# One transformer layer on eight cores: who normalises the probabilities, where the low parts of the weights lie, how the down weights are loaded

## Chip, cores, metric

The kernel runs on the 8 cores of one Trainium2 chip, in one launch. The metric is the device time of the slowest core in microseconds. Engines: PE (TensorE, with PEld for its weight loads), DVE (VectorE), ACT (ScalarE), POOL (GpSimd), SP (SyncE, which issues all transfers).

## What is computed

Two blocks on x of shape 2 x 512 x 512 (batch, tokens, channels). Both normalise first, and both add to x.

```
h = layernorm(x)
q, k, v = h @ ((codes - 8) * scales)         # 4-bit codes as int32; scales per 128 rows and column
q, k = rope(q), rope(k)                      # 32 query heads, 8 groups of keys and values, 128 wide
p = softmax(q @ k.T * 128**-0.5 + causal)    # per head, in fp32
x = x + (p @ v) @ ((o_codes - 8) * o_scales)
n = layernorm(x); n = n / sqrt(mean(n*n) + 1e-5) * ln_w
x = x + (silu(n @ gate.T) * (n @ up.T)) @ down.T     # 1792 wide
```

## The kernel before

Four cores share a batch; each owns 128 of its 512 query tokens (every fourth), and computes the keys and values of all 512. The attention goes group by group, g = 0 to 7: per group K, Q and V are projected, each in four products (one per 128 input channels, written `project.K0@g` to `project.V3@g`). x is split in an fp16 high and low part, so each product is two passes over the codes. ACT evicts the first product of a projection with its scale (`scaled`), DVE adds the other three (`summed`, lines 719 and 723). Four PSUM banks serve the products of group 0 and two those of the later groups, so PE runs ahead of the evictions by that much. The scores of the four heads of a group are computed for four tiles n = 0 to 3 of tokens, tile n against 128(n+1) keys (`scores`), then masked (DVE), `exp` (ACT, with the sum), `recip` (DVE), `normed` (POOL, line 446), transposed by PE (`turn`), copied by ACT (`copy_pt`), multiplied with v (`values`), copied (`copy_o`) and multiplied with the O weights (`out`), which DVE makes from codes and scales (`weigh`, line 748). There are three buffers of probabilities, used in turn.

`load.K@g` is one transfer of the codes of K for group g; the codes have two slots, even and odd g, so `load.K@2` waits until `convert.K@0` is done, and `load.O@g` until `weigh.3@(g-2)`. The transfers are issued by SP in one order (SP_STEPS), with its waits in that order, in one hardware queue. `convert` (POOL, some on ACT, lines 401 and 403) makes fp16 of the codes. `cosine`, `sine`, `rope_sum` and `swap` make the rotation. `center_x.2` normalises the third tile of x on POOL, the others on DVE.

After the attention come the second normalisation (`y.stats`, `y.center`, `y.var`, `y.root`, `y.rstd`, `z`) and 12 units of the feed-forward part: gate and up in four chunks each (512, 512, 512 and 256 columns) and down in four blocks. Units 0 and 1 are multiplied in fp32 as a whole. Each of the others is split into a high part (`split_hi`, line 476, ACT or DVE) and a low part (`split_lo`, line 484, DVE), and multiplied in three passes (line 1044). High and low parts have three buffers each, which lie over tensors of the attention and are therefore free only when those are done; a fourth unit waits for the first to be multiplied (`hi_free`, `lo_free`, lines 367 and 377). `silu` (ACT) and `gated` (DVE) give h, which PE transposes (`turn_h`). The down weights are loaded over the code buffers by one transfer of 3.5 MB (line 552), once all codes are used.

The order of work on every engine is written out by hand in five lists (SP_STEPS, POOL_STEPS, ACT_STEPS, DVE_STEPS, PE_STEPS, from line 91); each engine works through its list in order, and each step waits by semaphores for what it needs. A word such as `masked.2@7` is step masked of tile 2 in group 7.

Of the kernel before, what the change touches and what calls it, by code (L numbers as in the profile page):

```python
# [96 lines left out]
POOL_STEPS = in_order("""  # L97
    center_x.2@0 convert.K@0 convert.Q@0 convert.V@0 cosine.K@0 sine.K@0 convert.K@1 rope_sum.K@0 cosine.Q@0
    convert.Q@1 convert.Q@2 convert.K@2 cosine.K@1 normed.0@0 sine.K@1 rope_sum.K@1 cosine.Q@1 normed.1@0 cosine.K@2
    normed.2@0 normed.3@0 convert.Q@3 cosine.Q@2 normed.0@1 convert.K@3 normed.1@1 normed.2@1 sine.K@2 rope_sum.K@2  # L100
    normed.3@1 convert.K@4 convert.Q@4 convert.K@5 sine.K@3 cosine.Q@3 normed.0@2 cosine.K@3 rope_sum.K@3 normed.1@2
    cosine.K@4 normed.2@2 normed.3@2 cosine.Q@4 convert.K@6 convert.Q@5 sine.K@4 normed.0@3 normed.2@3 rope_sum.K@4
    normed.1@3 cosine.K@5 normed.3@3 sine.K@5 convert.Q@6 normed.0@4 convert.K@7 cosine.Q@5 normed.1@4 rope_sum.K@5
    normed.2@4 normed.3@4 sine.K@6 convert.Q@7 cosine.Q@6 cosine.K@6 normed.0@5 normed.1@5 normed.2@5 rope_sum.K@6
    normed.3@5 cosine.K@7 sine.K@7 rope_sum.K@7 normed.0@6 normed.1@6 normed.2@6 cosine.Q@7 normed.3@6 normed.0@7
    normed.1@7 normed.2@7 normed.3@7""")
ACT_STEPS = in_order("""
    root_x.0@0 root_x.1@0 x_hi.0@0 root_x.2@0 root_x.3@0 x_hi.1@0 x_hi.2@0 x_hi.3@0 scaled.K0@0 scaled.Q0@0 swap.K@0
    scaled.V0@0 swap.Q@0 scaled.K0@1 scaled.Q0@1 exp.0@0 convert.V@1 swap.K@1 exp.1@0 scaled.V0@1 swap.Q@1 copy_v@0
    exp.2@0 convert.V@2 scaled.K0@2 scaled.Q0@2 exp.3@0 copy_pt.0@0 convert.V@3 copy_pt.1@0 exp.0@1 copy_pt.2@0  # L110
    copy_pt.3@0 scaled.V0@2 swap.K@2 swap.Q@2 exp.1@1 exp.2@1 scaled.K0@3 copy_v@1 copy_o.1@0 exp.3@1 copy_pt.0@1
    copy_pt.1@1 scaled.Q0@3 swap.K@3 scaled.V0@3 copy_pt.2@1 copy_pt.3@1 swap.Q@3 scaled.K0@4 exp.0@2 exp.1@2
    convert.V@4 copy_v@2 copy_o.1@1 exp.2@2 scaled.Q0@4 copy_pt.0@2 swap.K@4 exp.3@2 convert.V@5 copy_pt.1@2
    copy_pt.2@2 scaled.V0@4 copy_pt.3@2 scaled.K0@5 exp.0@3 exp.1@3 swap.Q@4 exp.2@3 scaled.Q0@5 copy_v@3 copy_pt.0@3
    exp.3@3 copy_pt.1@3 copy_pt.2@3 scaled.V0@5 swap.K@5 copy_pt.3@3 copy_o.1@2 exp.0@4 exp.1@4 exp.2@4 scaled.K0@6
    convert.V@6 swap.Q@5 copy_v@4 copy_pt.0@4 copy_o.1@3 exp.3@4 scaled.Q0@6 swap.K@6 copy_pt.1@4 copy_pt.2@4
# [1019 lines left out]
```

## Time and profile before

| What | Value |
|---|---|
| Time, three timed runs | 188.0 us median (187.93 to 188.23) |
| Time of the profiled execution | 189.23 us |
| Its span on the slowest core (5) | 187.4 us; the eight cores 183.5 to 187.4 us |
| Busy in it | PE 171.6, DVE 149.6, ACT 104.7, POOL 88.7 us |
| Transfers | 42.96 MB, mean 229 GB/s |

The span goes from the first to the last instruction of a core. A busy PE is not PE at its peak: a matmul's modelled end overlaps the next one's start, so pauses of some 0.2 us between matmuls count as busy. Idle time is given before the instruction that ended it, with what released it. "PEclk" or the clock of a stretch is the share of TensorE's full 2.4 GHz that was granted.

### The profile page before, as it was taken

The numbers are of one execution on the slowest core, as the hardware profiler recorded it, in microseconds if no ns is written. First come the engines' busy times: TensorE is split into PE (matmuls) and PEld (weight loads), VectorE is DVE, ScalarE is ACT, GpSimd is POOL, SyncE is SP. The second block draws the span as 40 slices with busy tenths as digits, with TensorE's granted clock in tenths as the row PEclk, the third lists the DMA queues.
The fourth block names the chain that finished last, engine by engine and source line by source line (L and its number), as shares of the span: only waits on it lengthen the run. The fifth ranks groups of instructions, "written<-read, shape, count | busy, mean of one in ns | idle before, by whom it ended". The sixth has DMA issues, their size and how long they took to land. (4 is left out here: it accounts for less than half of the span.)

```text
span 187.4 us, 3076 instructions; the slowest of 8 cores (183.5 to 187.4 us)
## 1 busy us (share of the span) xinstructions
PE 171.6 (92%) x928; PEld 110.4 (59%) x928; DVE 149.6 (80%) x349; ACT 104.7 (56%) x234; POOL 88.7 (47%) x89
## 2 busy tenths in 40 slices
...
GB/s 171 215 304 332 315 171 295 287 274 324 355 323 72 280 315 257 299 308 311 219 315 261 295 264 191 143 247 94 302 276 317 367 343 267 2 0 0 2 0 56
DMA packets 8512, 42.96 MB, mean 229 GB/s; under 512 B 944, under 2 KB 1328, under 8 KB 4528
## 3 DMA queue, kind: packets, MB, share of 16 engines
...
q8 instruction: 7, 0.11, 0.3%
...
## 5 line engine op out<-in xcount | busy, mean ns | idle before, releaser
L446 POOL TENSOR_SCALAR probs<-probs,recips 128x128 f32<-128x128 f32 (+3 forms) x32 | 23.3, 731 | 26.9 <-DVE recips L740 25.7
L946 PE MATMUL bank<-o_weights,o_sb 128*128 128x512 f32 x64 | 31.6, 600 | 0.0
L898 PE MATMUL bank<-xt_hi,codes 128*128 128x512 f16 x60 | 22.9, 381 | 5.8 <-DVE part L719 2.1
L723 DVE SCALAR_TENSOR_TENSOR part<-bank,scales_sb,part 128x512 f32<-128x512 f32 x32 | 23.9, 746 | 4.4 <-ACT part L595 1.2
L748 DVE SCALAR_TENSOR_TENSOR o_weights<-codes_in,o_scales_sb 128x512 f32<-128x512 int32 x32 | 22.7, 729 | 3.8 <-DMA o_scales_sb<-o_scales 3.8
L624 ACT ACTIVATE swapped<-acc 64x512 f32<-64x512 f32 x32 | 20.1, 629 | 6.4 <-DVE acc L719 5.7
L403 POOL TENSOR_SCALAR codes<-codes_in 128x512 f16<-128x512 int32 (+1 forms) x17 | 21.4, 1257 | 4.5 <-DMA codes_in<-qkv_codes 3.2
L898 PE MATMUL bank<-xt_lo,codes 128*128 128x512 f16 x60 | 22.7, 379 | 0.0
L907 PE MATMUL bank<-roped 128*128 128x128 f32 (+3 forms) x64 | 22.3, 440 | 0.0
L602 ACT ACTIVATE probs<-probs,lowest 128x128 f32<-128x128 f32 (+3 forms) x32 | 17.8, 558 | 7.0 <-DVE lowest L733 6.9
L894 PE MATMUL bank<-xt_hi,codes 128*128 128x128 f16 x128 | 17.3, 219 | 3.6 <-POOL codes L403 2.9
L719 DVE SCALAR_TENSOR_TENSOR part<-bank,scales_sb,part 128x128 f32<-128x128 f32 x64 | 18.0, 342 | 2.8 <-ACT part L592 1.3
L733 DVE CUSTOM_DVE_ANT_0 probs<-bank,mask_sb 128x128 f32<-128x128 f32 (+3 forms) x32 | 15.2, 483 | 5.7 <-PE bank L907 4.6
L938 PE MATMUL bank<-pt,v_sb 128*128 128x128 f32 (+3 forms) x70 | 18.6, 411 | 0.0
L894 PEld LDWEIGHTS bank<-xt_hi,codes 128*128 128x128 f16 x128 | 12.3, 98 | 9.5 <-POOL codes L403 3.6
L610 ACT ACTIVATE pt<-bank 128x128 f32<-128x128 f32 (+3 forms) x32 | 13.3, 434 | 7.5 <-PE bank L916 7.4
L894 PE MATMUL bank<-xt_lo,codes 128*128 128x128 f16 x128 | 17.2, 219 | 0.0
L938 PEld LDWEIGHTS bank<-pt,v_sb 128*128 128x128 f32 x70 | 12.4, 190 | 7.8 <-issue 4.8
L898 PEld LDWEIGHTS bank<-xt_hi,codes 128*128 128x128 f16 x60 | 5.9, 98 | 18.7 <-DVE acc L719 3.5
L592 ACT ACTIVATE part<-bank,scales_sb 128x128 f32<-128x128 f32 x32 | 9.1, 368 | 10.6 <-PE bank L894 10.6
L946 PEld LDWEIGHTS bank<-o_weights,o_sb 128*128 128x128 f32 x64 | 11.0, 191 | 6.0 <-issue 3.6
L595 ACT ACTIVATE part<-bank,scales_sb 128x512 f32<-128x512 f32 x16 | 10.9, 682 | 6.0 <-PE bank L898 4.7
...
## 6 DMA issues: line engine op xcount, KB each, us to landing
...
```

What stands on the lines that cost most here:

```text
L403: last = ops.tensor_scalar(dst, src, -8.0, 1.0, ALU.add, ALU.mult)
L446: last = ops.tensor_scalar(p, p, by, 1.0, ALU.mult, ALU.mult)
L602: nc.scalar.activation(p, p, ACT.Exp, bias=lowest[:, nn:nn + 1], scale=-1.0, accum_out=sums[:, nn:nn + 1]).then_inc(p_exp, 1)
L624: nc.scalar.activation(swapped[to, w], acc[of, w], ACT.Copy).then_inc(swap_done[w], 1)
L719: last = nc.vector.scalar_tensor_tensor(out=head_of(dst, h), in0=head_of(src[:], h), scalar=by, in1=head_of(so_far, h), op0=ALU.mult, op1= ...
L723: last = nc.vector.scalar_tensor_tensor(out=dst, in0=src[:], scalar=by, in1=so_far, op0=ALU.mult, op1=ALU.add)
L748: nc.vector.scalar_tensor_tensor(out=o_weights[:, g % 2, n], in0=codes_in[:, g % 2, O_AT + n * HID:O_AT + (n + 1) * HID], scalar=-8.0, in1 ...
L894: last = nc.tensor.matmul(to, wq[:, h, kb], own, start=xx is xt_hi, stop=xx is xt_lo)
L898: last = nc.tensor.matmul(dst[:], wk[:, kb], xx[:, kb], start=xx is xt_hi, stop=xx is xt_lo)
L907: nc.tensor.matmul(s_bank[nn % 2][:, 0:seen(n)], roped[:, g % 2, Q, n * P:(n + 1) * P], roped[:, g % 2, K, 0:seen(n)], start=True, stop=Tr ...
L938: last = nc.tensor.matmul(to[:, u:end], v_sb[:, t], pt[:, t, u:end], start=t == 0, stop=t == end - 1)
L946: nc.tensor.matmul(y_bank[:], o_sb[:, g % 2, n * OWN:(n + 1) * OWN], o_weights[:, g % 2, n], start=False, stop=nn == NH - 1).then_inc(out_ ...
```

## The change

- `normed` of tiles 2 and 3 goes from POOL to ACT, in all eight groups.
- The low parts are written over the weights that they come from (`lo_of`); `w_lo` and `lo_free` are gone. The high parts have seven buffers, of which the first (`w_hi_early`) lies over nothing.
- The down weights are loaded in four transfers (`load_down`), each after the codes under it are used.
- All five lists are new. Among the differences: SP issues `load.K@2` and `load.K@1` before V of group 0 and the rope tables; the gate and up chunks go in the order 2, 3, 4, 1; POOL converts K@0 before `center_x.2`; ACT loads the Sqrt table after `z.hi` (before: ahead of `copy_pt.3@7`); at the end of the attention DVE splits more units before the second normalisation; PE starts `own` and `out` at other places and turns h 0 after unit 2 (before: 3).

```diff
-SM_BUFS, SUM_BUFS, UNIT_BUFS = 3, 6, 3
+SM_BUFS, SUM_BUFS, UNIT_BUFS = 3, 6, 7
...
-    load_x.0@0 load_x.1@0 load_x.2@0 load_x.3@0 load_small.scales@0 load.K@0 load.Q@0 load.V@0 load_small.rope_k@0
-    load_small.mask@0 load_small.rope_q@0 load.K@1 load.Q@1 load.V@1 load.V@2 load.Q@2 load.K@3 load.K@2 load.Q@3
-    load.O@0 load.V@3 load.K@4 load_small.own@0 load.Q@4 load.V@4 load.O@1 load.V@5 load.K@5 load.Q@5 load.O@2
-    load.K@6 load.Q@6 load.K@7 load.V@7 load.O@3 load.V@6 load.Q@7 load_ffn@2 load.O@4 load_ffn@1 load.O@5 load.O@6
-    load.O@7 load_ffn@3 load_ffn@4""")
+    load_x.0@0 load_x.1@0 load_x.2@0 load_small.scales@0 load_x.3@0 load.K@0 load.Q@0 load.K@2 load.K@1
+    load_small.mask@0 load.V@0 load_small.rope_k@0 load_small.rope_q@0 load_small.own@0 load.Q@1 load.K@3 load.V@1
+    load.Q@2 load.Q@3 load.K@4 load.V@2 load.O@0 load.V@3 load.Q@4 load.K@5 load.V@4 load.O@1 load.V@5 load.Q@5
+    load.Q@6 load.K@6 load.K@7 load.O@2 load.V@6 load.O@3 load_ffn@2 load.V@7 load_down.0@0 load.Q@7 load.O@4 load.O@5
+    load_ffn@3 load.O@6 load_ffn@4 load.O@7 load_ffn@1 load_down.2@0 load_down.1@0 load_down.3@0""")
...
+    convert.K@0 center_x.2@0 convert.Q@0 convert.V@0 convert.K@1 cosine.K@0 sine.K@0 cosine.Q@0 convert.Q@1
+    rope_sum.K@0 cosine.K@1 convert.K@2 sine.K@1 convert.Q@2 normed.0@0 cosine.Q@1 convert.Q@3 rope_sum.K@1
...
+    root_x.0@0 root_x.1@0 root_x.2@0 root_x.3@0 x_hi.0@0 x_hi.1@0 x_hi.2@0 x_hi.3@0 scaled.K0@0 scaled.Q0@0 swap.K@0
+    scaled.V0@0 swap.Q@0 scaled.K0@1 scaled.Q0@1 swap.K@1 convert.V@1 exp.0@0 scaled.V0@1 copy_v@0 exp.1@0 copy_pt.0@0
+    exp.2@0 scaled.K0@2 swap.Q@1 exp.3@0 scaled.Q0@2 convert.V@2 normed.2@0 copy_pt.1@0 swap.K@2 normed.3@0
+    scaled.V0@2 copy_pt.2@0 copy_pt.3@0 convert.V@3 exp.0@1 scaled.K0@3 exp.1@1 swap.Q@2 exp.2@1 scaled.Q0@3 exp.3@1
...
+    copy_pt.3@6 split_hi.4@0 copy_o.1@6 copy_v@7 exp.2@7 exp.3@7 normed.3@7 normed.2@7 copy_pt.0@7 copy_pt.1@7
+    copy_pt.2@7 copy_pt.3@7 split_hi.7@0 copy_o.0@7 copy_o.1@7 z.hi@0 table.Sqrt@0 y.root@0 split_hi.6@0 table.Silu@0
+    silu.0@0 silu.1@0 y.keep@0 h_hi.0@0 split_hi.10@0 split_hi.11@0 h_hi.1@0 silu.2@0 h_hi.2@0 silu.3@0 h_hi.3@0""")
...
-    recip.0@6 weigh.0@5 recip.1@6 recip.2@6 summed.Q3@7 masked.3@6 sine.Q@7 recip.3@6 rope_sum.Q@7 summed.V1@7
-    weigh.1@5 weigh.2@5 masked.0@7 summed.V2@7 masked.1@7 weigh.3@5 weigh.0@6 recip.0@7 summed.V3@7 recip.1@7
-    masked.2@7 masked.3@7 recip.2@7 weigh.1@6 weigh.2@6 weigh.3@6 recip.3@7 weigh.0@7 weigh.1@7 weigh.2@7 split_hi.3@0
-    weigh.3@7 split_lo.3@0 y.stats@0 y.center@0 split_hi.2@0 y.var@0 z.lo@0 split_lo.2@0 y.rstd@0 gated.0@0
-    split_lo.4@0 split_hi.5@0 split_lo.5@0 gated.1@0 split_lo.6@0 h_lo.0@0 split_lo.7@0 split_hi.8@0 gated.2@0
+    recip.0@6 masked.2@6 summed.Q3@7 recip.1@6 recip.2@6 weigh.0@5 masked.3@6 sine.Q@7 rope_sum.Q@7 recip.3@6
+    masked.0@7 masked.1@7 summed.V1@7 summed.V2@7 weigh.1@5 recip.0@7 weigh.2@5 weigh.3@5 summed.V3@7 weigh.0@6
+    split_hi.2@0 masked.2@7 masked.3@7 weigh.1@6 weigh.2@6 recip.1@7 weigh.3@6 recip.2@7 recip.3@7 split_hi.8@0
+    split_hi.3@0 split_lo.2@0 weigh.0@7 weigh.1@7 split_hi.5@0 weigh.2@7 weigh.3@7 split_lo.4@0 y.stats@0 y.center@0
+    y.var@0 split_lo.7@0 split_lo.8@0 z.lo@0 y.rstd@0 split_lo.6@0 split_lo.3@0 gated.0@0 split_lo.5@0 gated.1@0
+    split_lo.10@0 h_lo.0@0 split_hi.9@0 h_lo.1@0 split_lo.9@0 gated.2@0 split_lo.11@0 h_lo.2@0 gated.3@0 h_lo.3@0
...
-    out.2@6 values.0@7 values.1@7 out.3@6 out.0@7 out.1@7 out.2@7 out.3@7 warm.z@6 warm.z@5 warm.z@4 warm.z@0 warm.z@1
-    warm.z@7 warm.z@2 warm.z@3 z.turn@0 unit.0@0 unit.1@0 unit.2@0 unit.3@0 turn_h.0@0 unit.4@0 unit.5@0 turn_h.1@0
+    turn_v@7 out.1@5 out.2@5 out.3@5 out.0@6 turn.1@7 out.1@6 turn.2@7 turn.3@7 out.2@6 values.0@7 values.1@7 out.3@6
+    out.0@7 out.1@7 out.2@7 out.3@7 warm.z@6 warm.z@5 warm.z@4 warm.z@0 warm.z@1 warm.z@7 warm.z@2 warm.z@3 z.turn@0
...
+        def hi_of(i):
+            slot = i % UNIT_BUFS
+            return w_hi_early[:] if slot == 0 else w_hi_late[:, slot - 1]
...
         def hi_free(eng, i):
-            if i < UNIT_BUFS:
-
+
+            if i >= UNIT_BUFS:
+                eng.wait_ge(unit_done, SPLIT[i - UNIT_BUFS] + 1)
+            elif i in (1, 2):
                 eng.wait_ge(pj_done, product(NKV, K, 0))
-                eng.wait_ge(pj_summed, SUMMED_UP_TO[-1])
+            elif i in (3, 4):
+                eng.wait_ge(pj_done, product(NKV, K, 0))
                 for w in (K, Q, V):
...
-            lo_free(eng, i)
             eng.wait_ge(w_hi_set[slot], i // UNIT_BUFS + 1)
-            ops.tensor_tensor(w_lo[:, slot, 0:n], src, w_hi[:, slot, 0:n], ALU.subtract).then_inc(w_lo_set[slot], 1)
+            ops.tensor_tensor(lo_of(u), src, hi_of(i)[:, 0:n], ALU.subtract).then_inc(w_lo_set[slot], 1)
...
+            def load_down(j):
+
+                f, n = DOWN_BLOCKS[j]
+                first, end = f * HID, (f + n) * HID
+                for slot, g in ((0, NKV - 2), (1, NKV - 1)):
+                    at = slot * CODES
+                    for w in (K, Q, V, O):
+                        if first < at + CODE_LAST[w] and at + CODE_FIRST[w] < end:
+                            if w == O:
+                                sp.wait_ge(o_weighed, HPG * (g + 1))
+                            else:
+                                sp.wait_ge(code_conv[w], g + 1)
+                sp.dma_start(down[:, f:f + n], down_dram.rearrange("p (f c) -> p f c", c=HID)[:, f:f + n]).then_inc(down_in[j], 16)
```

## Rows read from the trace of the kernel before

**Rows 1.** Spans and mean granted clock of three of the eight cores.

```profile
core 0: 183.5 us, clock 0.989
core 3: 186.4 us, clock 0.982
core 5: 187.4 us, clock 0.965
```

**Rows 2.** Stretches: length, engines' busy us, clock, DMA share; core 5, last core 3.

```profile
10.00:20.00 10.00, 6.35 (x76) 4.66 (x76) 6.85 (x18) 4.86 (x10) 5.45 (x5) 1.00 0.99 316
20.00:30.00 10.00, 7.68 (x54) 3.86 (x54) 9.35 (x24) 5.38 (x11) 9.51 (x8) 1.00 0.79 251
30.00:40.00 10.00, 7.51 (x40) 3.12 (x41) 8.64 (x24) 7.34 (x17) 5.93 (x7) 1.00 0.99 271
40.00:50.00 10.00, 9.67 (x57) 5.92 (x57) 8.87 (x27) 8.87 (x21) 7.70 (x10) 1.00 1.01 334
160.00:170.00 10.00, 10.00 (x44) 8.37 (x43) 8.28 (x8) 4.63 (x5) 0.00 (x0) 0.81 0.00 1
10.00:20.00 10.00, 7.08 (x75) 5.82 (x75) 6.54 (x17) 4.47 (x11) 5.16 (x5) 0.83 1.00 313
```

**Rows 3.** Timeline of PE on core 5: start, us, what, idle before.

```profile
15.71 0.23 PE L894 MATMUL bank<-xt_hi,codes 128*128 128x128 f16 x1 [2.44 <-POOL codes L403]
21.74 0.39 PE L898 MATMUL bank<-xt_hi,codes 128*128 128x512 f16 x1 [1.09 <-DVE acc L719]
```

**Rows 4.** Timeline of POOL on core 5.

```profile
9.16 0.76 POOL L568 TENSOR_SCALAR up<-up,neg_mean,rstd 128x512 f32<-128x512 f32 x1 [7.33 <-DVE rstd L785]
10.25 0.62 POOL L403 TENSOR_SCALAR codes<-codes_in 128x512 f16<-128x512 int32 x1 [0.33 <-DMA codes_in<-qkv_codes]
13.76 2.59 POOL L403 TENSOR_SCALAR codes<-codes_in 128x2048 f16<-128x2048 int32 x2 [2.88 <-DMA codes_in<-qkv_codes]
30.46 0.37 POOL L446 TENSOR_SCALAR probs<-probs,recips 128x128 f32<-128x128 f32 x1 [0.32 <-DVE recips L740]
```

**Rows 5.** Timeline of SP's issues on core 5, and GB/s in 40 slices.

```profile
3.04 1.37 SPq L516 DMA_DIRECT2D codes_in<-qkv_codes  x3
129.09 0.33 SPq L516 DMA_DIRECT2D codes_in<-o_codes  x1
GB/s 171 215 304 332 315 171 295 287 274 324 355 323 72 280 315 257 299 308 311 219 315 261 295 264 191 143 247 94 302 276 317 367 343 267 2 0 0 2 0 56
```

**Rows 6.** Timeline of DVE on core 5, early.

```profile
17.61 2.38 DVE L719 SCALAR_TENSOR_TENSOR part<-bank,scales_sb,part 128x128 f32<-128x128 f32 x8 [1.31 <-ACT part L592]
```

**Rows 7.** Groups by form: busy us, mean ns, idle before with its releasers; core 5.

```profile
L446 POOL TENSOR_SCALAR probs<-probs,recips 128x512 f32<-128x512 f32 x8 | 7.4, 927 | 10.8 <-DVE recips L740 9.6 <-PE bank L894 1.1
L446 POOL TENSOR_SCALAR probs<-probs,recips 128x384 f32<-128x384 f32 x8 | 6.4, 804 | 5.0 <-DVE recips L740 5.0
L446 POOL TENSOR_SCALAR probs<-probs,recips 128x128 f32<-128x128 f32 x8 | 4.9, 608 | 8.8 <-DVE recips L740 8.7
L595 ACT ACTIVATE part<-bank,scales_sb 128x512 f32<-128x512 f32 x16 | 10.9, 682 | 6.0 <-PE bank L898 4.7 <-PE bank L965 1.2
L610 ACT ACTIVATE pt<-bank 128x384 f32<-128x384 f32 x8 | 3.9, 490 | 0.6 <-PE bank L916 0.6
```

**Rows 8.** Timeline of DVE on core 5, end of the attention.

```profile
139.42 1.90 DVE L748 SCALAR_TENSOR_TENSOR o_weights<-codes_in,o_scales_sb 128x512 f32<-128x512 int32 x3 [3.85 <-DMA o_scales_sb<-o_scales]
142.97 2.28 DVE L484 TENSOR_TENSOR w_lo<-up,w_hi 128x2048 fp32r<-128x2048 f32 x1
145.17 0.69 DVE L849 BATCH_NORM_STATS2 stats<-bank 128x6 f32<-128x512 f32 x1
```

**Rows 9.** Timeline of ACT on core 5, end of the attention.

```profile
136.64 1.28 ACT L672 ACT_TABLE_LOAD   x1
148.18 1.92 ACT L476 ACTIVATE w_hi<-gate 128x2048 fp32r<-128x2048 f32 x1
```

**Rows 10.** Timeline of PE on core 0, feed-forward.

```profile
172.78 0.50 PE L1044 MATMUL bank<-w_hi,ht_hi 128*128 128x512 f32 x1 [0.42 <-DVE w_lo L484]
```

More of the change, by code:

```diff
@@ L97 @@
-POOL_STEPS = in_order("""
[L98 to L106, printed above, removed]
@@ L107 @@
-ACT_STEPS = in_order("""
[L108 to L116, printed above, removed]
-    scaled.V0@6 swap.Q@6 exp.0@5 exp.1@5 copy_pt.3@4 scaled.K0@7 convert.V@7 exp.2@5 copy_o.1@4 copy_v@5 copy_pt.0@5
-    exp.3@5 copy_pt.1@5 copy_pt.2@5 scaled.Q0@7 swap.K@7 copy_pt.3@5 exp.0@6 exp.1@6 exp.2@6 swap.Q@7 copy_v@6
-    copy_pt.0@6 exp.3@6 copy_o.1@5 scaled.V0@7 copy_pt.1@6 copy_pt.2@6 copy_pt.3@6 exp.0@7 exp.1@7 exp.2@7 copy_o.1@6
-    copy_v@7 copy_pt.0@7 exp.3@7 copy_pt.1@7 copy_pt.2@7 table.Sqrt@0 copy_pt.3@7 copy_o.0@7 copy_o.1@7 z.hi@0
-    split_hi.4@0 y.root@0 table.Silu@0 silu.0@0 silu.1@0 y.keep@0 split_hi.6@0 h_hi.0@0 split_hi.7@0 silu.2@0 h_hi.1@0
-    h_hi.2@0 silu.3@0 split_hi.10@0 split_hi.11@0 h_hi.3@0""")
@@ L123 @@
 DVE_STEPS = in_order("""
-    look.0@0 moment.0@0 variance.0@0 look.1@0 inverse.0@0 moment.1@0 center_x.0@0 look.2@0 variance.1@0 look.3@0
-    moment.2@0 inverse.1@0 moment.3@0 variance.2@0 variance.3@0 center_x.1@0 inverse.2@0 inverse.3@0 x_lo.0@0
-    center_x.3@0 x_lo.1@0 scale_up.q@0 scale_up.kv@0 x_lo.2@0 x_lo.3@0 summed.K1@0 summed.K2@0 summed.K3@0 summed.Q1@0
+    look.0@0 moment.0@0 variance.0@0 look.1@0 inverse.0@0 moment.1@0 variance.1@0 look.2@0 center_x.0@0 inverse.1@0
+    moment.2@0 center_x.1@0 scale_up.q@0 variance.2@0 look.3@0 inverse.2@0 moment.3@0 variance.3@0 inverse.3@0
@@ L127 @@
+    scale_up.kv@0 center_x.3@0 x_lo.0@0 x_lo.1@0 x_lo.2@0 x_lo.3@0 summed.K1@0 summed.K2@0 summed.K3@0 summed.Q1@0
     summed.Q2@0 summed.V1@0 summed.Q3@0 summed.V2@0 summed.V3@0 sine.Q@0 summed.K1@1 summed.K2@1 rope_sum.Q@0
[L128 to L130 removed]
@@ L286, in layer @@
         gate_in, up_in = ([sem(f"{n}_in{j}") for j in range(len(CHUNKS))] for n in ("gate", "up"))
-        down_in, stored = sem("down_in"), sem("stored")
+        down_in, stored = [sem(f"down_in{j}") for j in range(len(DOWN_BLOCKS))], sem("stored")
         zeroed, mask_zeroed, ident_set, scales_set = (
@@ L547, in _ @@
             steps(SP_STEPS, emit)
-            for w in (Q, K, V):
-                sp.wait_ge(code_conv[w], NKV)
-            sp.wait_ge(o_weighed, HPG * NKV)
-            sp.dma_start(down[:], down_dram.rearrange("p (f c) -> p f c", c=HID)).then_inc(down_in, 16)
             sp.wait_ge(result_set, 1)
```

143 lines of the change are left out of this document (81 added, 62 removed).

## The prediction

> **What bounds the kernel now.** I read the spans of the cores first, then the stages, then what PE waits for in the stages that have idle time, and last the queues that feed those places.
>
> The spans [rows 1]: core 5 is the slowest with 187.4 us; it has a granted clock of 0.81 in the feed-forward part [rows 2], while core 3 needs 186.4 us without it and core 0 183.5 us. The profiled execution took 189.23 us, 1.8 us more than its span. The timed runs have a median of 188.0 us, 1.2 us under it: 186.4 + 1.8 = 188.2 us is core 3, so I take it that the timed runs end on a core that is late from the start rather than on one with the lower clock. Both kinds are priced below.
>
> The stages [rows 2]: PE is idle for 3.65, 2.32 and 2.49 us in the three stretches from 10 to 40 us, 0.33 us from 40 to 50 us, and not at all at 160 to 170 us, where the clock is 0.81. From 40 us on PE is the bound, and its matmuls are the same before and after the change. So the change can win only what PE idles: 8.8 us from 10 to 50 us, and small pieces behind. In the same early stretches DVE is busy for 9.35 and 8.64 us of 10 (20 to 40 us), so the greater part of that idle time is PE waiting for DVE's evictions, and DVE has not less of them afterwards.
>
> The places: PE stands 2.44 us for the converted Q codes at 15.71 and 1.09 us for DVE at 21.74 [rows 3]. The Q codes are converted by POOL from 13.76 us, after 2.88 us of waiting for the transfer, and center_x.2 sits in that queue from 9.16 us [rows 4].
>
> **The change, part by part.**
>
> *The start, SP's order.* K, Q and V of group 0 are issued from 3.04 us, three issues in 1.37 us, with all small loads behind [rows 5]. Now load.K@2 is third; it waits for convert.K@0, and behind it in SP's queue stand K@1, the mask, V@0, both rope tables, own and Q@1. convert.K@0 runs 10.25 to 10.87 us [rows 4], so all these are issued from 10.9 us on. For Q@0 that is a gain: until 14.1 us the transfers moved (171 + 215 + 304) GB/s x 4.69 us = 3.2 MB [rows 5], and only 2.35 MB (x, scales, K@0, Q@0) stand ahead of Q@0's end. The 0.85 MB between is 2.8 us at 304 GB/s, so Q@0 lands between 10.9 and 13.7 us; I take 12.0, as part of the 0.85 MB came after Q@0 anyway. POOL: convert.K@0 to 10.87, center_x.2 (0.76 us, now behind it) to 11.6, convert.Q@0 12.0 to about 13.9 (the pair of conversions took 2.59 us, 0.62 of it V's). Before it ended at 15.7. The price is center_x.2: 1.7 us later than before, and with it turn_x.2, x_hi.2, x_lo.2 and the last columns of first_k, some 0.5 us of which reaches first_k's end (before, PE was through it 2.44 us ahead of 15.71). PE's Q products so start near 14.0 instead of 15.7. DVE cannot use all of it: it is busy with K's sums until near 16.3, and now 0.5 later; its Q sums began at 17.61 [rows 6] and begin at about 16.6. Term: **-1.0 us**; bounds -1.7 (all of PE's gain) and +0.5 (Q@0 lands no earlier, only center_x.2 is late).
>
> V@0 is the cover that must hold: issued at about 12.3 us behind K@2, K@1 and the mask (0.6 MB, 2 us at 304 GB/s), landing near 15.5, converted by 16.2; PE wants it at about 16.0, and DVE at 18.6. Held, by little on PE and by 2 us on DVE.
>
> *10 to 40 us, who normalises.* POOL gives up 16 instructions, 8 x 0.927 + 8 x 0.804 = 13.8 us [rows 7]. On ACT the same has no row; the nearest are the scaled eviction of 512 columns, 0.682 us, and the copy of 384, 0.490 us [rows 7]: 16 x 0.59 = 9.4 us, bounds 7.8 and 10.9. ACT is busy for 104.7 us of 187.4, POOL 88.7; neither becomes the bound (ACT's fullest stretch is 8.87 of 10 at 40 us [rows 2], and that one gets 1.2 us more). What counts is the queue: POOL waited 9.6 and 5.0 us for reciprocals ahead of these 16 [rows 7], with conversions and rope products behind it. Now ACT waits, with its first evictions (scaled) behind, which PE and DVE need. The new ACT order also puts scaled.V0@1 before most of the softmax, so that the V products of group 1 find their banks free earlier. I take half of PE's idle time at 30 to 40 us: **-1.2 us**, bounds -2.5 (all of it) and +1.2 (one reciprocal late by POOL's mean wait of 14.6/16 = 0.9 us, on ACT, and an eviction behind it).
>
> The first normalisation of 128 columns on POOL took 0.37 us, the eight of them 0.608 in the mean [rows 4, 7]: something holds POOL up for 0.24 us each. The Trainium skill, "SBUF — State Buffer", section "Who interferes with whom", names it: GpSimd and a DVE operation with two SBUF inputs lock each other out for a whole instruction. By that rule the 16 moved instructions also stop holding DVE up, by an estimate of 0.5 us in the first two groups (4 x 0.24, half of it DVE's), and the forecast would be 185.3; the trace agrees that POOL is held up, and I leave DVE's side out of the sum.
>
> *40 to 140 us.* The orders differ everywhere (out of a group comes about one product later, projections earlier). PE is full before, so an order can only lose; what it can win is the 0.33 us idle of 40 to 50 us [rows 2] and a few such pieces behind. Term 0, bounds -0.5 and +1.5, the latter the size of PE's largest single waits [rows 3] once.
>
> *The end of the attention.* O@7 and its scales land at 139.4 us, issued at 129.1 [rows 5, 8]; the last weigh waited 3.85 us for them. Behind it stand four weighs, one cast and one low part, 5.75 us, until y.stats at 145.17. Now it is again four weighs, one cast (split_hi.5) and one low part (split_lo.4), in another order, so 5.75 us again. The second normalisation starts by this chain. The issue waits for weigh.3@5, which in the new order stands ahead of summed.V3@7 as before it nearly did, so it moves forward with the rest. Term **+0.4 us**; bounds 0 and +2.2 (the landing stays at 139.4 and the early gain is lost here). The 0.4 is for the splits moved ahead (high parts 8 and 3, low part 2, the last 2.28 us alone): they fill DVE's 3.85 us of waiting and may reach a little beyond.
>
> *The table load* of Sqrt stood under the last turn (136.64, 1.28 us) and now stands between z.hi and y.root [rows 9]. Behind it: y.root, split_hi.6, the Silu load, silu.0. z.hi ends near 148.3; 1.28 + 0.2 + 0.2 + 1.92 + 1.28 + 0.2 puts silu.0 at 153.4, and its product is needed after units 0 to 2, at 158 us. Cost 0; if the cover were gone, 1.5 us.
>
> *The feed-forward part.* Seven high buffers take away ACT's and DVE's waits for units; low parts over the weights take no buffer. Where the clock is 0.81 PE has no idle time there [rows 2]: 0 us. On core 0, at full clock, PE waits once, 0.42 us, for a low part [rows 10]: **-0.4 us**, and core 3 is of that kind. The four pieces of down arrive earlier than one; before, its high part waited for a unit and not for the transfer, so 0 us. gate and up of chunk 0 are issued last, behind O@7: 4 MB from about 128 us at 0.3 MB/us end at 142, and unit 0 starts at 146: hidden by 4 us.
>
> Sum: -1.0 - 1.2 + 0 + 0.4 + 0 - 0.4 = -2.2 us for a core at full clock, -1.8 for core 5: its profiled 189.23 becomes 187.4. The median: 188.0 - 2.2 = **185.8 us**.
>
> **The rivals.**
> *Given back.* The early gain comes, but O@7's landing does not move: y.stats again near 145.2, only the 0.4 remains or less; 187.6 to 188.3. For it: 3.85 us of waiting at just this landing. Against: its issue hangs on DVE, which runs ahead with the rest. This is also the case in which seven buffers relieve what bounds nothing. Chance 0.17.
> *The start or the end runs late: slower.* Place: O@7's landing. load_ffn@4 (1 MB) now stands between O@6 and O@7, and DVE's two weighs, cast, two weighs and low part stand as one chain behind the landing. It decides once the landing is later than 139.4 us: each us costs one. A weigh.3@5 held back by one 2.2 us low part or stall gives 141.6 and 188.0 + 2.2 = 190.2. For: a cast now parts the weighs, and ACT's new queue can hold the softmax back that DVE waits for. Against: DVE's idle time before the landing. Chance 0.19.
> *The clock.* Cores 3 and 5 differ in granted clock [rows 1], core 5 sits at 0.81 while at work without pause. If the fuller PE brings 0.81 to the core that is slow from the start, that core pays what core 5 pays against core 0, 3.9 us, less the gain: 188.0 + 3.9 - 2.2 = 189.7. The Trainium skill, "TensorE: Matmul & The Clock Gate", section "Seeing it yourself", states that a current limit can take a whole die to 13/16 of its clock when several of its cores run dense matmuls; the 0.81 of core 5 agrees with the level [rows 2] and no row here shows a whole die at it. Chance 0.05.
> *More than forecast.* PE's halts at 13 and 20 us are followed by a clock of 0.83 in the mean of 10 to 20 us on core 3 [rows 2]. If they vanish, its bounds -1.7 and -2.5 hold together: 188.0 - 4.2 = 183.8. Chance 0.11.
>
> **How the numbers follow.** Forecast 0.48 (own range 184.6 to 187.4). What a measurement can tell from no change is 0.4 us. Faster: 0.48 + 0.11 + 0.04 of the first rival = 0.63. Same: 0.13, the rest of it. Slower: 0.19 + 0.05 = 0.24. Range: down to the sum of the early bounds, 183.8, up to 188.9, which takes in the first rival and the nearer part of the slower ones; about 0.18 is left out.
>
> **What would show it.** PE's wait before the first Q product below 1 us and that product near 14.0; DVE's first Q sum before 17.0; PE idle at 30 to 40 us below 1.5; PE's idle time from 60 us no more than now; y.stats near 143.5; on a core at full clock no wait for a low part. Wrong if O@7 lands later than 139, if PE shows waits for normalised tiles 2 and 3, or if 0.81 begins earlier than before.

## The result: slower by 1.1%

The changed kernel took 189.87 us (median of 11 runs, 188.53 to 191.57) beside 187.68 us for the kernel before (11 runs, 186.78 to 188.23) on the same chip: ratio 1.0108, 95% interval 1.0080 to 1.0136. A second measurement (e12), beside new executions of the kernel before, gave 1.0119 [1.0081, 1.0157]. In some executions of every kernel the cores of a die show a lower granted clock and the time is a few per cent longer; the ratios and intervals in this document are of the others. Forecast were 185.8 us, a range of 183.8 to 188.9, and "faster". The sign was wrong, and the time lies outside the range.

Spans and clocks of the profiled execution (190.33 us), to set beside [rows 1]:

```profile
core: us from the first to the last instruction, mean granted TensorE clock
core 0: 186.0 us, clock 1.000
core 3: 188.2 us, clock 0.991
core 5: 186.6 us, clock 1.000
```

Core 5 was 187.4 us at 0.965 and is 186.6 us at 1.000: its stretch at 0.81 is gone [rows 2]. That stretch cost it about 3.8 us: by the measure of idle time below, core 5 of the kernel before loses that much more than core 0 from the transpose of z to the end. The honest comparison is between cores near full clock: core 0 went from 183.5 to 186.0 us, core 3 from 186.4 to 188.2.

The stretches of core 5, to set beside [rows 2] (columns as there); the last row is core 3:

```profile
core 5: us, PE busy (x) PEld busy (x) DVE busy (x) ACT busy (x) POOL busy (x), PEclk, DMA share, GB/s
10.00:20.00 10.00, 6.78 (x78) 4.96 (x78) 7.56 (x17) 5.69 (x12) 4.85 (x6) 1.00 0.94 250
20.00:30.00 10.00, 7.79 (x54) 3.94 (x54) 8.74 (x21) 5.16 (x12) 9.16 (x8) 1.00 0.95 299
30.00:40.00 10.00, 7.29 (x41) 2.98 (x42) 9.48 (x25) 8.58 (x20) 9.48 (x8) 1.00 1.00 283
40.00:50.00 10.00, 9.07 (x54) 4.72 (x51) 9.41 (x28) 8.14 (x17) 6.54 (x7) 1.00 0.99 311
90.00:100.00 10.00, 9.38 (x58) 5.67 (x58) 9.78 (x15) 5.18 (x15) 6.92 (x7) 1.00 0.98 315
160.00:170.00 10.00, 10.00 (x50) 8.17 (x48) 7.05 (x6) 4.65 (x5) 0.00 (x0) 1.00 0.00 0
40.00:50.00 10.00, 8.62 (x54) 6.03 (x55) 8.34 (x26) 7.09 (x17) 6.41 (x6) 0.83 0.98 297
```

The page's busy times of each engine, on core 3:

```profile
PE 169.6 (90%) x928; PEld 107.2 (57%) x928; DVE 150.2 (80%) x349; ACT 114.2 (61%) x250; POOL 75.5 (40%) x73
```

From 30 to 50 us PE is less busy than before (7.29 and 9.07 against 7.51 and 9.67), and 90 to 100 us, where it had been nearly full (9.70), holds only 9.38. POOL's share has fallen as intended.

**One measure for all runs.** A busy PE hides small waits, since its matmuls overlap. So for each matmul the time to the next start was taken, less the shortest usual spacing of that kind (0.216 us for 512 columns of fp16, 0.056 for 128). Summed between landmarks of the program this is PE's idle time by stage; mean of the eight cores in us, stages ending with the transpose of V of group 0 to 7 (v0 to v7), the last output product, the transpose of z, and the end (slow clock counts as idle there):

```
                       v0    v1    v2    v3    v4    v5    v6    v7   out   z    ff
before              12.04  6.06  1.73  0.46  0.42  0.78  0.13  0.51  0.12 0.31  3.08
changed             11.78  7.28  1.68  1.09  0.86  1.19  0.53  0.14  0.35 0.25  1.49
changed, 2nd time   12.04  7.56  1.68  1.09  0.91  1.07  0.64  0.14  0.33 0.30  1.49
e1 buffers alone    12.16  6.24  1.73  0.46  0.42  0.77  0.13  0.51  0.35 0.31  2.14
e8 before, out late 11.95  6.17  3.24  0.51  0.32  0.77  0.13  0.50  0.23 0.38  2.19
e5 out early        11.99  8.25  2.05  2.12  0.86  1.18  0.59  0.14  0.37 0.28  1.51
e6 no norm on ACT   12.06  7.34  1.70  0.90  0.81  0.99  0.35  0.14  0.39 0.21  1.47
e11 no norm at all  12.19  6.89  5.69  1.00  0.81  0.61  0.34  0.11  0.17 0.23  1.47
e9 weigh moved      11.99  7.54  1.53  1.09  0.88  0.79  0.59  0.14  0.30 0.35  2.51
e13 sine moved      11.75  7.44  1.69  1.09  0.95  1.12  0.53  0.14  0.18 0.27  1.49
e14 three moved     11.94  7.27  1.85  1.09  2.20  0.46  0.53  0.14  0.34 0.26  1.49
e7 combination      12.14  6.10  1.73  0.46  0.42  0.78  0.13  0.52  1.69 0.05  1.65
e10 the same, +1    11.99  6.10  1.73  0.46  0.42  0.77  0.13  0.58  0.20 0.05  1.66
```

Changed less before: -0.3 up to v0 (0.0 the second time); +1.2 from v0 to v1; +1.9 from v2 to v6; -0.4 and +0.2 at the end of the attention; and about -0.7 in the feed-forward part (median core 2.28 against 1.52; the mean of before has two slow-clock cores in it). Added up this is +1.8 us for the first profile and +2.4 for the second, beside +2.2 in the medians. The loss lies between 25 and 115 us, where the forecast had put -1.2 and 0.

A part of the +1.2 is the clock. Cores 2 and 3 of the changed kernel were granted 0.83 in the mean of 40 to 50 us (0.50, that is 1.2 GHz, from 42 to 43 us on core 3), and lose 8.0 and 8.5 us from v0 to v1; the six at 1.00 lose 6.9 to 7.1. The kernel before had such a stretch on cores 3 and 7 at 20 to 30 us (0.83), and lost 6.4 us there against 5.8 to 6.1. So 0.2 to 0.3 us of the mean is clock, but 1.5 us on core 3, the slowest of this profile. PE's busy time from 30 to 40 us (7.19 and 8.06 us on cores 2 and 3, 7.18 on core 0, which kept its clock) does not tell which core it meets.

### The profile page after: what moved, and what is told of

Read it like the earlier page. It is cut to its first block, busy times and chain, and to the rows that moved or that the text cites. A ratio compares the mean times of both kernels' runs of the same rounds, so it can differ in the third digit from the quotient of the medians.

```text
span 188.2 us, 3068 instructions; the slowest of 8 cores (185.0 to 188.2 us)
## 1 busy us (share of the span) xinstructions
PE 169.6 (90%) x928; PEld 107.2 (57%) x928; DVE 150.2 (80%) x349; ACT 114.2 (61%) x250; POOL 75.5 (40%) x73
## 4 chain that ended last, share of the span: by engine, by line
PE 58%; DVE 12%; issue 6%; ACT 3%; DMA 3%; DVEq 1%; SPq 0%; ACTq 0%
PE bank L1063 13%; PE bank L917 9%; PE bank L965 8%; PE bank L926 7%; PE bank L957 7%; PE bank L913 5%; PE bank L1036 4%; PE bank L935 3%; DMA o_scales_sb<-o_scales 3%; DVE gate_lo L489 2%; DVE part L742 2%; DVE w_hi_late L482 2%; DVE acc L742 2%; DVE o_weights L767 2%; ACT swapped L643 1%
## 5 line engine op out<-in xcount | busy, mean ns | idle before, releaser
L409 POOL TENSOR_SCALAR codes<-codes_in 128x512 f16<-128x512 int32 (+1 forms) x17 | 21.1, 1239 | 20.8 <-DMA codes_in<-qkv_codes 19.8
L926 PE MATMUL bank<-roped 128*128 128x128 f32 (+3 forms) x64 | 23.2, 456 | 0.2 <-issue 0.2
L767 DVE SCALAR_TENSOR_TENSOR o_weights<-codes_in,o_scales_sb 128x512 f32<-128x512 int32 x32 | 22.1, 716 | 1.5 <-issue 1.5
L913 PE MATMUL bank<-xt_hi,codes 128*128 128x128 f16 x128 | 18.0, 223 | 4.1 <-DVE acc L742 1.9
L452 POOL TENSOR_SCALAR probs<-probs,recips 128x128 f32<-128x128 f32 (+1 forms) x16 | 9.8, 612 | 22.4 <-DVE recips L759 22.0
L913 PE MATMUL bank<-xt_lo,codes 128*128 128x128 f16 x128 | 17.9, 223 | 0.0
L913 PEld LDWEIGHTS bank<-xt_hi,codes 128*128 128x128 f16 x128 | 12.6, 100 | 8.8 <-DVE acc L742 2.4
L466 POOL TENSOR_TENSOR roped<-acc,rope_q_sb 128x512 f32<-128x512 f32 x8 | 11.3, 1408 | 10.7 <-PE bank L917 6.7
L935 PEld LDWEIGHTS bank<-ident,probs 128*128 128x128 f32 x80 | 10.3, 147 | 7.7 <-issue 3.2
## 6 DMA issues: line engine op xcount, KB each, us to landing
gate<-gate_w SPq DMA_DIRECT2D x3, 1024.0 KB, 13.7
```

The costliest lines, as they stand in the source:

```text
L409: last = ops.tensor_scalar(dst, src, -8.0, 1.0, ALU.add, ALU.mult)
L767: nc.vector.scalar_tensor_tensor(out=o_weights[:, g % 2, n], in0=codes_in[:, g % 2, O_AT + n * HID:O_AT + (n + 1) * HID], scalar=-8.0, in1 ...
L913: last = nc.tensor.matmul(to, wq[:, h, kb], own, start=xx is xt_hi, stop=xx is xt_lo)
L926: nc.tensor.matmul(s_bank[nn % 2][:, 0:seen(n)], roped[:, g % 2, Q, n * P:(n + 1) * P], roped[:, g % 2, K, 0:seen(n)], start=True, stop=Tr ...
```

## The experiments

**e1, buffers, pieces and in-place low parts alone.** The changed kernel's code with the five order lists of before, down's four loads at the end of SP's list.

> The kernel before with seven high buffers, low parts over the weights and down in four pieces, but with the five lists of before (the four down loads at SP's end). Theory 1 (the feed-forward part won 0.7 us in the changed kernel and all the loss lies in the attention's new lists): the attention ends where it did, the last high and low parts no longer wait; 0.3 to 0.8 us faster than before, ratio 0.996 to 0.999. Theory 2 (the buffers and in-place low parts themselves cost, by slower splits or transfers beside the attention): 1.000 or more, with split_lo longer than 2.28 us or the down pieces delaying gate and up.

Ratio 1.0016 [0.9992, 1.0040]; PE's idle time is as before up to the end of the attention, and the expected gain in the feed-forward part is missing. Seven buffers win nothing measurable while the old order of splits runs; the loss is in the order lists, the move of `normed` to ACT among them.

**e2, the opposite: before, with normed.2 and normed.3 on ACT.**

```
-POOL: normed.2@g normed.3@g
+ACT:  ... normed.2@g copy_pt.1@g ... normed.3@g copy_pt.2@g ...
```

> The kernel before with normed of tiles 2 and 3 on ACT (ahead of copy_pt.1 and copy_pt.2 of the same group), nothing else. Theory 1 (normalising on ACT is not what costs; PE idles for DVE's evictions): within 0.5 us of before, ratio 0.997 to 1.003. Theory 2 (ACT's queue then holds evictions and copies back, one wait of some 0.1 us a tile over 16 tiles): 1 to 2.5 us slower, ratio 1.006 to 1.013, with PE's idle time from 57 to 120 us up from 2.3 to 4 us.

Ratio 1.071 [1.0659, 1.0761], far beyond both theories: 13 us more idle time, 3.2 of it from v1 to v2 and 4.7 in the stage to v7. On core 5 PE waits 6.9 us in seven places for tiles that ACT has yet to normalise, 3.1 us in the longest (until 135.04 us), where the normalising stood behind an exponential, a copy and an eviction in ACT's queue; ACT itself waits only 2.1 us for reciprocals. So in a queue that wasn't ordered for it the normalising comes too late. That it also holds back the evictions behind it is not shown.

The reverse (e3), the 16 back on POOL behind normed.1 of their group inside the changed orders, gives no time: in that order the engines wait for each other in a ring and the program never ends. One engine's old list among the others' new ones wasn't run, so which engine's list costs what stays open.

**e4, the changed kernel with before's start** (SP's order to V@1, center_x.2 first on POOL, own@0 at its old place).

> The changed kernel with the start of before: SP's order up to V of group 1, center_x.2 first on POOL, DVE, ACT and PE as before up to the end of x_lo, x_hi and turn_x, and the product with own back in group 3. Theory 1 with the start as a part of the loss: center_x.2 was 2.96 us of PE's idle time on the late core and V of group 0 landed at 19.3 us; undoing it brings 0.5 to 1.2 us, ratio to before 1.004 to 1.009. Theory 3 (the start costs nothing, as turn_v of group 0 is reached within 0.5 us of before on every core): 1.009 to 1.013.

1.0199 [1.0124, 1.0275], slower than both theories, but with cores 0, 1, 6 and 7 at a clock of 0.956 to 0.967 in its profile; its one execution without such cores took 191.16 us, 1.3% over the kernel before. The idle time is the better witness: 12.18 up to v0 against 11.78 and 12.04, and 7.12 from v0 to v1, so the loss remains. The new start is worth 0.1 to 0.4 us, not 1.0, and doesn't cause what follows.

**e8 and e5, the postponed output products.** In the changed order out.0@0 stands behind project.K2@4, in before behind project.Q1@3. My theory after the first result: while DVE bounds (to 60 us) PE could have done them for nothing.

```
 e8, before:   -project.Q1@3 out.0@0 scores.0@2 project.Q2@3 out.1@0 project.Q3@3
               +project.K2@4 out.0@0 ...  out.1@0 out.2@0
 e5, changed:  -project.K2@4 out.0@0 turn.0@2 project.K3@4 project.Q0@4 out.1@0
               +project.Q3@3 out.0@0 ... project.V0@3 out.1@0 turn_v@2
```

> The kernel before with only those two products moved the other way: out.0@0 behind the third K product of group 4 and out.1@0 ahead of out.2@0, nothing else changed. Theory 1: PE's idle time up to the end of the attention grows by 1.0 to 1.7 us (21.5 to about 23 on core 0), ratio 1.005 to 1.010. Theory 2: it moves by less than 0.3 us, ratio within 0.2% of 1.

> The changed kernel with two products of the output projection put back to where the kernel before had them on PE: out.0@0 behind the third Q product of group 3 (it stood behind the third K product of group 4), out.1@0 behind the first V product of group 3. Theory 1 (work that PE could do while DVE bounds it was postponed and comes on top later, 2 x 0.86 us): the attention ends 1.3 to 1.7 us earlier than in the changed kernel (near 145.8 us on core 0 in place of 147.4), the cumulated idle time of PE at the transpose of V of group 3 is back to about 19.7 us on core 0 (21.0 changed, 19.6 before), ratio 1.002 to 1.005. Theory 2 (the loss comes from ACT's longer queue): the idle time moves by less than 0.4 us, ratio stays 1.008 to 1.013.

e8 came out as this theory has it: 1.0062 [1.0029, 1.0095], +1.5 us of idle time in the stage that lost its filler, and nothing given back. e5 went against it: 1.0247 [1.0192, 1.0302], +0.4 and +1.0 us instead of -1.3. In the changed kernel PE itself bounds from 50 us (9.76 of 10 busy at 50 to 60 us) and the same two products there hold up DVE's sums: summed.V3@3 ends 2.5 us later on core 5, 1.0 of it from before V3@2. (The 8.25 from v0 to v1 isn't the edit's, the orders are the same up to there. Four cores, 0, 2, 6 and 7, were granted 0.83 in the mean of 40 to 50 us, where the changed kernel had two such cores; they lose 8.4 to 9.2 us in this stage. That is about 0.6 us of the mean. The rest is not explained; core 1 loses 9.0 us at a clock of 1.00.) The theory describes the kernel before and falls for the changed one.

**e6 and e11, normalising left out,** first that of ACT (tiles 2 and 3), then also that of POOL.

> The changed kernel with the normalising of tiles 2 and 3 left out (16 instructions on ACT of 0.61 to 0.72 us; PE turns the unnormalised probabilities once their exponential is there), so part of the result is not normalised. Theory 2 (ACT's normalising is what costs): most of the loss goes, attention on core 0 ends before 145.5 us (147.4 changed), ratio 0.998 to 1.003. Theory 1 (order of PE): the idle time at the end of the attention falls by less than 0.8 us, ratio 1.005 to 1.010.

> The changed kernel with all normalising left out, that of ACT and that of POOL (tiles 0 and 1): PE turns the unnormalised probabilities once their exponentials are there, so the result is not normalised. It lightens ACT by 16 and POOL by 16 instructions. If the loss of the middle comes from POOL's share (its waits for reciprocals, what it holds up on DVE): PE's idle time from the second to the seventh transpose of V falls from 4.1 us (mean of cores) to below 2.8, ratio at or below 1.003. If it comes from how PE's, DVE's and ACT's orders of products and sums fit each other: it falls by less than 0.8 us, ratio 1.005 to 1.012.

e6: 1.0187 [1.0119, 1.0255] from three executions, above the ranges of both theories; idle time 0.6 us less than changed over v2 to v6, as theory 1 had it, and the waits for ACT's normalised tiles (0.52 us ahead of turn.3@0, 0.31 ahead of turn.2@1, means of the cores) are replaced by waits for sums one step on. So by the idle time ACT's new work costs at most 0.6 us. e11 was to be as fast as the changed kernel or faster. It is slower, 1.0251 [1.0179, 1.0323] from three executions, with 4 us more idle time from v1 to v2, on all cores. Timeline of core 5 there (start, us, engine, line, what; L464 is a rotary product, L407 POOL's conversion of codes, L471 a rotary sum, L765 a weighing, L924 the scores), and its stretch from 55 to 60 us:

```profile
52.72 1.59 POOL L464 TENSOR_TENSOR roped<-acc,rope_k_sb 128x512 f32<-128x512 f32 x1 [4.04 <-DVE acc L740]
53.11 1.75 DVE L765 SCALAR_TENSOR_TENSOR o_weights<-codes_in,o_scales_sb 128x512 f32<-128x512 int32 x1
54.40 2.22 POOL L407 TENSOR_SCALAR codes<-codes_in 128x2048 f16<-128x2048 int32 x1
54.92 2.24 DVE L471 TENSOR_TENSOR roped<-roped,swapped 128x512 f32<-128x512 f32 x1
57.25 0.46 PE L924 MATMUL bank<-roped 128*128 128x128 f32 x2 [2.08 <-issue]
55.00:60.00 5.00, 2.92 (x21) 2.63 (x19) 4.67 (x12) 1.95 (x5) 1.62 (x1) 0.76 0.99 296
```

The rotary sum takes 0.68 us when nothing is in its way. Here it begins while POOL converts (54.40 to 56.62) and ends 0.54 us after POOL has: it stood until POOL let go. The weighing ahead of it had stood behind POOL's rotary product in the same way. PE waited 2.08 us; the trace names no releaser, but the scores read this sum and start 0.09 us after its end. With less work on POOL the conversion came at a worse moment.

The wait is not all of the 4 us. After it the granted clock falls on six of the eight cores (0.76 in the mean of the last row above). Cores 6 and 7 stayed at 1.00 and lose 3.1 us more than in the changed kernel in this stage, the six 4.2 to 4.6: over 1 us is clock.

**e9, the same collision in the changed kernel.** Before, the longest of the 32 weighings took 1.06 us. Changed, core 5 (L767 weighing, L466 rotary product, L409 conversion):

```profile
91.21 1.26 POOL L466 TENSOR_TENSOR roped<-acc,rope_k_sb 128x512 f32<-128x512 f32 x1
91.22 1.80 DVE L767 SCALAR_TENSOR_TENSOR o_weights<-codes_in,o_scales_sb 128x512 f32<-128x512 int32 x1
93.74 0.39 PE L917 MATMUL bank<-xt_hi,codes 128*128 128x512 f16 x1 [0.62 <-DVE acc L742]
98.24 1.90 POOL L409 TENSOR_SCALAR codes<-codes_in 128x2048 f16<-128x2048 int32 x1 [2.82 <-DMA codes_in<-qkv_codes]
98.40 2.28 DVE L767 SCALAR_TENSOR_TENSOR o_weights<-codes_in,o_scales_sb 128x512 f32<-128x512 int32 x1
```

The first collision is on all eight cores, 1.80 us each time; one like the second on cores 0, 2 and 5, since POOL's start there hangs on a transfer. The edit:

```
-... summed.V2@5 weigh.3@2 summed.V3@5 ... rope_sum.Q@5 weigh.0@3
+... summed.V2@5 summed.V3@5 ... rope_sum.Q@5 weigh.3@2 weigh.0@3
```

> The changed kernel once more, unaltered, beside the runs of this call on the same chip. Expected 1.008 to 1.014 of the kernel before, like the first measurement (1.0108).

> The changed kernel with one instruction of DVE moved: the weighing weigh.3@2, which in all eight cores of the changed kernel takes 1.80 us in place of 0.68 where it starts 0.01 us behind a rotary product of POOL (91.22 and 91.21 us on core 5), stands directly ahead of weigh.0@3, where POOL is idle. Theory A (the two engines hold each other up, and here the delay reaches PE through the sums behind it): the summing of V of group 5 ends about 1.1 us earlier, PE's idle time of the stage between the transposes of V of groups 4 and 5 falls from 1.2 us (mean of cores) to 0.5 to 0.8, the attention ends 0.4 to 1.0 us earlier, ratio 0.002 to 0.005 below that of the changed kernel in this call. Theory B (PE has slack there, the length of DVE's instruction doesn't matter): within 0.2 us, ratio unchanged.

The wait of PE (0.80 us ahead of project.K1@6, mean of cores) is gone, the sum V3@5 follows V3@4 17.3 us later instead of 18.3, and the stage v4 to v5 falls from 1.1 or 1.2 to 0.79, inside the expected range and at its upper end, as four cores now meet the conversion near 98 us. Ratio 1.0087 [1.0042, 1.0133] against 1.0119 [1.0081, 1.0157] beside the same executions of the kernel before: 0.3% less, as theory A has it, though the intervals overlap. The idle time shows the gain, the ratio alone does not.

**e13 and e14, DVE's order inside a group.**

```
 e13: -summed.K2@2 sine.Q@1 summed.K3@2        +summed.K2@2 summed.K3@2 sine.Q@1
 e14: e13, e9's edit, and  -weigh.3@1 summed.V1@4 summed.V2@4  +summed.V1@4 summed.V2@4 weigh.3@1
```

> The changed kernel with one rotary product of DVE moved: sine.Q@1, which takes 1.20 us beside a conversion on POOL and stands between the sums K2 and K3 of group 2, goes behind the sum K3. PE's longest idle of the changed kernel between 24 and 120 us hangs on that sum: 1.27 us (mean of eight cores) ahead of the second Q product of group 2. Theory A (DVE's order inside this group causes the loss between 24 and 45 us): that idle falls below 0.6 us, no other takes it over for more than 0.3 us, attention ends 0.5 to 1.0 us earlier, ratio 0.003 to 0.006 below the changed kernel's 1.011 to 1.012. Theory B (PE only waits somewhere else, because DVE has the same sums to do until 45 us): the idle there falls, the sum of idle between 24 and 120 us (13.7 us) falls by less than 0.3 us.

> The same, and with it weigh.3@2 ahead of weigh.0@3 (as measured alone before) and weigh.3@1 behind the sum V2 of group 4, where PE stands idle 0.56 us ahead of the products V1 and V2 of that group. Three instructions of DVE moved, nothing else changed against the changed kernel. Theory A: the three gains add up, 1.2 to 2.0 us less idle on PE, ratio 1.000 to 1.005. Theory B: only that of weigh.3@2 (0.4 us) shows, ratio 1.007 to 1.010.

e13: theory B. 1.0136 [1.0102, 1.0170]. The 1.27 us ahead of project.Q1@2 fall to 0.42, and Q2@2 (0.54), scores.0@1 (0.43) and V0@2 (0.68 for 0.44) take them over; idle time from 24 to 120 us 13.6 against 13.7. e14: neither theory. The waits ahead of V1@4 and V2@4 stay at 0.34 and 0.22, so weigh.3@1 wasn't their cause, and moved by 3 us it meets a conversion. Core 5 of e14 (L410 conversion, L768 weighing, L927 scores):

```profile
74.33 1.90 POOL L410 TENSOR_SCALAR codes<-codes_in 128x2048 f16<-128x2048 int32 x1
75.14 1.62 DVE L768 SCALAR_TENSOR_TENSOR o_weights<-codes_in,o_scales_sb 128x512 f32<-128x512 int32 x1
77.03 0.91 PE L927 MATMUL bank<-roped 128*128 128x384 f32 x2 [1.07 <-DVE lowest L753]
```

0.94 us longer, and the stage v3 to v4 goes from 0.9 to 2.2; ratio 1.0202 [1.0157, 1.0247].

**e7 and e10, a better kernel.** e7: before's attention orders, the changed code, and of the changed orders those around the feed-forward part.

> Attention orders of the kernel before with the changed kernel's buffers (low parts in place, seven high buffers, down in four pieces), and of the changed orders only those around the feed-forward: its weights loaded in the order 2, 3, 4, 1, the high parts of units 2, 3 and 8 and the low part of unit 2 on DVE ahead of the norm of y, the high parts of units 4 and 7 on ACT, the changed order of PE behind the attention. If the 0.7 us that the feed-forward won on cores 0 and 3 is worth the same without the loss in the attention: ratio 0.995 to 0.998, the part behind z 1.4 to 1.7 us of idle PE in place of 2.1 to 2.3. If the splits only crowd DVE around the last group: ratio 0.999 to 1.003.

1.0030 [1.0003, 1.0057]. The feed-forward part won what it should (1.65, where cores at full clock of the kernel before have 2.28), the last stage of the attention lost 1.6. Core 5 of e7, DVE's casts of weights now in the gap where it had waited for O@7:

```profile
135.66 1.21 DVE L483 CAST w_hi_early<-gate 128x2048 fp32r<-128x2048 f32 x1
135.84 2.64 POOL L453 TENSOR_SCALAR probs<-probs,recips 128x512 f32<-128x512 f32 x1 [1.92 <-DVE recips L760]
136.78 2.24 DVE L483 CAST w_hi_late<-up 128x2048 fp32r<-128x2048 f32 x2
138.53 0.66 PE L936 MATMUL bank<-ident,probs 128*128 128x128 f32 x4 [1.41 <-POOL probs L453]
```

The normalising of tile 3 takes POOL 0.69 us in the kernel before, with DVE idle, and 2.64 us here. This time POOL is the one held up, by two casts one behind the other: it ends 0.47 us after the second (138.47 and 138.00). PE's wait names it. e10 moves that single instruction:

```
-POOL: ... normed.2@7 normed.3@7
+ACT:  ... copy_pt.1@7 normed.3@7 copy_pt.2@7 table.Sqrt@0 ...
```

> The third combination (attention orders of before, feed-forward of the change) with one normalising moved: that of tile 3 of group 7 runs on ACT behind the copy of the turned tile 1, where POOL took 2.64 us for it beside DVE's rounding of weights (0.69 us in the kernel before, with DVE idle). Theory A (the two engines hold each other up): the wait of 1.4 us on PE goes, idle time of PE in the last stage of the attention falls from 1.69 us to below 0.4, ratio 0.994 to 0.998. Theory B (the rounding of weights crowds the end of the attention in another way): ratio stays at 1.000 to 1.004.

Ratio 0.9908 [0.9871, 0.9945], median 187.62 beside 188.97: faster than both kernels, and faster than theory A had it. The stage at the end of the attention fell to 0.20 us, as expected. In idle time e10 is only 0.7 to 0.8 us better than the kernel before on a core at full clock; its slowest core gains more (185.3 us beside 186.9, mean of the executions without a slow clock) than its mean core (184.2 beside 185.2), and why is not shown. The instruction on ACT, core 5, and the spans of e10:

```profile
136.18 0.72 ACT L451 ACTIVATE probs<-probs,recips 128x512 f32<-128x512 f32 x1
136.71 1.82 DVE L483 CAST w_hi_late<-up 128x2048 fp32r<-128x2048 f32 x2
```

```profile
core 0: 183.2 us, clock 0.991
core 3: 183.9 us, clock 0.988
core 5: 183.3 us, clock 0.988
core 7: 185.6 us, clock 0.991
```

## Why the prediction was wrong, step by step

Two steps failed, the term of 0 for 40 to 140 us and the gain of 1.2 us at 10 to 40 us: together they were to bring -1.2 us and brought about +3.1.

*40 to 140 us: 0 forecast, +1.9 measured, beyond the bound of +1.5.* This is the stretch from v2 to v6 (57 to 115 us). "PE is full before, so an order can only lose" was right; the fault was to take the term at 0 after that sentence. The later output products, which in before's order are worth 1.5 us (e8), are not shown to be part of this loss: in the changed order putting two of them back costs 1.4 us more (e5). Of the loss 0.3 to 0.4 us is the collision at 91 us (e9), up to 0.6 us ACT's normalising (e6). The rest, some 1 us, stays open: single moves inside DVE's list only hand PE's waits on (e13) or make new collisions (e14). That it belongs to how the new lists fit each other is the likely reading, not a shown one.

*10 to 40 us: -1.2 forecast, +1.2 measured (v0 to v1), the bound on the other side.* POOL did give up its 16 instructions, and ACT took 0.612 and 0.718 us for them, inside the bounds. But PE's idle time there hangs on DVE: DVE went from 8.64 to 9.48 us of 10 at 30 to 40 us, and PE stood idle for 2.71 us of it (below 1.5 was to be the sign of success). The named sign of being wrong, waits for normalised tiles 2 and 3, was there too: 0.52 and 0.31 us (e6). The row that says so was in the prediction [rows 2] ("DVE has not less of them afterwards") and was overruled by half of an idle time that POOL didn't cause. The two comparisons of that stage don't end at the same step (turn_v@1 stands two V products later now), which flatters before by a few tenths; from the first instruction to v2 the loss is +0.9, the start's gain of 0.3 taken off. 0.2 to 0.3 us of it is the half clock on cores 2 and 3.

*The start: -1.0 forecast, -0.1 to -0.4 measured.* Timeline of core 5, to set beside [rows 3, 4] (L587 center_x, L972 turn_x, L409 conversions, L913 the first Q product); the last row is core 3's, the conversion of V@0:

```profile
10.70 1.03 POOL L587 TENSOR_SCALAR up<-up,neg_mean,rstd 128x512 f32<-128x512 f32 x1
11.79 1.09 PE L972 MATMUL bank<-ident,up 128*128 128x128 f32 x8 [2.73 <-POOL up L587]
12.73 1.90 POOL L409 TENSOR_SCALAR codes<-codes_in 128x2048 f16<-128x2048 int32 x1 [1.00 <-DMA codes_in<-qkv_codes]
15.61 0.22 PE L913 MATMUL bank<-xt_hi,codes 128*128 128x128 f16 x1 [0.53 <-ACT part L614]
19.36 1.31 POOL L409 TENSOR_SCALAR codes<-codes_in 128x512 f16<-128x512 int32 x2 [4.18 <-DMA codes_in<-qkv_codes]
```

Q@0 came as forecast (12.7 within 10.9 to 13.7) and its conversion ended at 14.63, but the first Q product starts at 15.61, before 15.71: PE's 2.44 us of waiting have moved ahead of the first K products, where turn_x.2 waits 2.73 us for center_x.2. The late center_x.2 was the mis-sized term (0.5 us of it was to reach PE; nearly all of its 1.8 did). DVE's first Q sum began at 18.03 us, not before 17.0. V@0 was there at 17.6 us on core 5 and at 19.3 us on core 3, not 15.5, with the DMA engines busy for 0.94 of the time from 10 to 20 us on core 5; which transfers it shared them with is not shown.

*The end of the attention: +0.4 forecast, about -0.1 measured (-0.4 up to v7, +0.2 behind it).* O@7's scales land at 142.8 us on core 5 (issued 132.1), 3.4 us later: the named condition "later than 139" held. The chain behind the landing took the 5.75 us worked out, and y.stats began at 148.61 us in place of 145.17. But the late landing cost only 0.2 us ahead of the last output products in the mean of the cores, as the attention itself ended 3.2 us later (147.3). The rival of the late landing had the sign, not the mechanism; that its 190.2 us lies near the measured time is luck.

*Feed-forward, -0.4 on a core at full clock:* the mechanism held (core 0 of the changed kernel waits for no low part), the size was 0.7 (core 0: 2.1 to 1.4). *Table load:* 0, as forecast; silu.0 began at 156.6 us, 3.2 us later than worked out. *Clock:* the mean clocks of the changed kernel's profile are 0.981 or more, so the rival of 0.81 did not occur; the slow-clock core 5 of before makes the changed kernel look better in one row than it is. What did occur is the half clock near 42 us on two cores, which no rival had. *More than forecast* did not occur either.

*POOL and DVE.* The Trainium skill, "SBUF — State Buffer", section "Who interferes with whom", was cited for one direction only: fewer instructions on POOL hold DVE up less. The measured rows agree with its rule of a whole instruction, at 1.12 us in e9's case and 1.56 in e11's. In e7 the 1.95 us that POOL lost are more than one instruction, two casts of 1.21 us, and a cast reads one tensor of SBUF, not two. That such a hold-up goes by which two instructions meet, so that an order with less work can hold more, is what the forecast left out.
